# One kernel, three edits: a long filter as band matrices, a statistics instruction in the layer norm, a state scan that reads PSUM; and fewer clears of semaphores

## The edit

- The long filter: for each channel a 128 x 128 band matrix is multiplied past v (tokens on the partitions, 32 columns: 16 batches of two channels). The matrices are fetched by DMAs that read each padded filter 128 times, each row one element further on, in 8 chunks of 16 channels (2048 rows of 512 B, 1 MB each); 6 of them are issued in the layer norm ahead. The result comes out with tokens reversed in its order, is copied out of PSUM by DVE, turned by PE, and copied by ACT. The convolutions and the short filter run on DVE in halves of 8 batches, without padding; POOL has no work in this stage.
- `layernorm`: `bn_stats` and `bn_aggr` for each batch, then one instruction for each batch that subtracts and scales, on DVE and ACT.
- `scan_channels`: the input of the scan is written back into PSUM and scanned from there. Of the product of states and c DVE makes one half, POOL the other; ACT copies that half of c out of PSUM.
- `Stage`: semaphores are cleared together when over 90 are spent; the barrier at a stage's exit goes with the clear. The block inside a stage ends as before.
- The constants come in two parts, the second one with the loads of the first layer norm.

```diff
+FIRST_W = sum(CONST_AT[name][2] for name in FIRST_CONSTANTS)
 
...
+                free_spent(self.nc)
         self.ctx.close()
+def free_spent(nc):
+    nc.clear_and_free_semaphores(Stage.spent)
+    nc.all_engine_barrier()
+    Stage.spent = []
 
...
+            @block.gpsimd
+            def _(pool):
+                pool.memset(small[:], eps).then_inc(eps_ready, 1)
...
+                def count(some):
+                    for b in some:
+                        last = dve.bn_stats(out=stats[:, b], in_=x[:, b])
+                    return last
+                def aggregate(k):
+                    h = slice(HALVES[k].start, HALVES[k].stop)
+                    dve.wait_ge(counted, k + 1)
+                    for b in HALVES[k]:
+                        last = dve.bn_aggr(out=mean_var[:, :, b], in_=stats[:, b])
+                    if rms:
+                        c.link(last)
+                        c.link(dve.tensor_tensor(mean_squared[:, h], mean_var[:, 0, h], mean_var[:, 0, h], ALU.mult))
+                        last = dve.tensor_tensor(mean_var[:, 1, h], mean_var[:, 1, h], mean_squared[:, h], ALU.add)
+                    last.then_inc(summed, 1)
+                def invert(k):
+                    h = slice(HALVES[k].start, HALVES[k].stop)
                     dve.wait_ge(std_ready, k + 1)
...
+                    last = dve.reciprocal(inv[:, h], std[:, h])
+                    if not rms:
+                        c.link(last)
+                        last = dve.scalar_tensor_tensor(shift[:, h], mean_var[:, 0, h], -1.0, inv[:, h], ALU.mult, ALU.mult)
+                    last.then_inc(inverted, 1)
+                def apply(g, k):
+                    dve.wait_ge(inverted, k + 1)
+                    for b in batches(g):
+                        if rms:
+                            last = dve.tensor_scalar(xn[:, b], x[:, b], inv[:, b:b + 1], None, ALU.mult)
+                        else:
+                            last = dve.tensor_scalar(xn[:, b], x[:, b], mean_var[:, 0, b:b + 1], inv[:, b:b + 1], ALU.subtract, ALU.mult)
+                    last.then_inc(normed_by_dve, 1)
+                count(HALVES[0]).then_inc(counted, 1)
+                aggregate(0)
+                count(batches(2))
+                invert(0)
+                count(batches(3)).then_inc(counted, 1)
+                aggregate(1)
+                apply(1, 0)
+                invert(1)
+                apply(2, 1)
+                dve.wait_ge(turned, 3)
+                if scale is None:
...
+                def apply(g, k):
+                    act.wait_ge(inverted, k + 1)
+                    for b in batches(g):
+                        last = act.activation(xn[:, b], x[:, b], ACT.Identity, scale=inv[:, b:b + 1],
+                                              bias=0.0 if rms else shift[:, b:b + 1])
+                    last.then_inc(normed_by_act, 1)
+                def take(g, turn):
+                    act.wait_ge(turned, turn)
+                    act.activation(xT[:, group(g)], pt[:, g], ACT.Identity,
                                    bias=bias if bias is not None else 0.0, scale=scale if scale is not None else 1.0)
+                act.wait_ge(eps_ready, 1)
+                act.activation(unused[:], small[:], ACT.Sqrt)
+                act.wait_ge(summed, 1)
+                act.activation(std[:, 0:B // 2], mean_var[:, 1, 0:B // 2], ACT.Sqrt, bias=small[:]).then_inc(std_ready, 1)
+                apply(0, 0)
+                act.wait_ge(summed, 2)
+                act.activation(std[:, B // 2:B], mean_var[:, 1, B // 2:B], ACT.Sqrt, bias=small[:]).then_inc(std_ready, 1)
+                take(0, 1)
+                apply(3, 1)
+                take(1, 2)
+                take(3, 4)
 
...
+                sp.dma_start(K_tile[:, 0:FIRST_W], consts[:, 0:FIRST_W]).then_inc(loaded, 16)
+                sp.wait_ge(loaded, 48)
...
         load_constants(nc, K, KT[:], X[:], w["x"], w["constants"], K["ctx"], K["ctxT"], w["ctx_1024"])
...
         pick = s.sb("pick_row", [3 * 2 * N, 2, 2, P], BF16)
         p_b = s.ps("p_b", [P, 2, HALF, T])
         p_c = s.ps("p_c", [P, 2, HALF, T])
-        names = "passed picked b_ready b_used c_ready c_used decayed cleared u_ready scanned added zeroed chain"
...
+                def turn(n, j, i):
                     wait(pool, S["c_ready"], 2 * (n - 1), alone=S["passed"])
                     pool.tensor_copy(pick[:, j], bcast(ident[:, :, i, j], 2, P)).then_inc(S["picked"], 1)
-
-                def clear(n, j, i):
                     wait(pool, S["decayed"], n + 1, alone=S["passed"])
                     pool.memset(decay[:, j, :, 0:1], 0.0).then_inc(S["cleared"], 1)
...
                     if isinstance(n, int) and n == 0:
                         pool.wait_ge(S["zeroed"], 1)
                     else:
                         sum_up(n - 1, 1 - j)
 
                 def sum_up(n, j):
...
+                    wait(pool, S["c_copied"], n + 1, alone=S["passed"])
+                    wait(pool, S["scanned"], n + 1, alone=S["passed"])
+                    wait(pool, S["high_added"], n - 1, alone=S["passed"])
+                    pool.tensor_tensor(by_c_high[:, j], h[:, j, HIGH], c_high[:, j], ALU.mult).then_inc(S["high_by_c"], 1)
+                    wait(pool, S["low_by_c"], n + 1, alone=S["passed"])
+                    wait(pool, S["low_added"], n, alone=S["passed"])
+                    pool.tensor_tensor(y[:, LOW], y[:, LOW], by_c_low[:, j], ALU.add).then_inc(S["low_added"], 1)
+                    wait(pool, S["high_by_c"], n + 1, alone=S["passed"])
+                    wait(pool, S["high_added"], n, alone=S["passed"])
...
                 def turn(n, j, i):
                     wait(pe, S["picked"], n + 1)
...
+                    wait(pe, S["scanned"], n)
+                    spread(p_b, 0, pick[:, j, 0], S["b_ready"])
+                    spread(p_b, 1, pick[:, j, 0], S["b_ready"])
+                    wait(pe, S["c_copied"], n)
+                    spread(p_c, 1, pick[:, j, 1], S["c_ready"])
+                    wait(pe, S["low_by_c"], n)
+                    spread(p_c, 0, pick[:, j, 1], S["c_ready"])
                 first_then_loop(pe, N, turn)
 
...
                     wait(act, S["scanned"], n - 1)
                     act.activation(decay[:, j], delta, ACT.Exp, scale=a2[:, i, j:j + 1]).then_inc(S["decayed"], 1)
+                    wait(act, S["c_ready"], 2 * n + 1)
+                    wait(act, S["high_by_c"], n - 1)
...
+                    for hf, half in enumerate((LOW, HIGH)):
                         wait(dve, S["b_ready"], 2 * n + hf + 1)
-                        dve.tensor_tensor(halves(hc[:, j])[hf], halves(u)[hf], p_b[:, hf], ALU.mult).then_inc(S["b_used"], 1)
-                    wait(dve, S["b_used"], 2 * n + 2)
+                        dve.tensor_tensor(p_b[:, hf], u[:, half], p_b[:, hf], ALU.mult).then_inc(S["input_ready"], 1)
+                    wait(dve, S["input_ready"], 2 * n + 2)
                     wait(dve, S["cleared"], n + 1)
-                    wait(dve, S["c_used"], 2 * n)
-                    dve.tensor_tensor_scan(h[:].rearrange(flat), decay[:, j].rearrange(flat), hc[:, j].rearrange(flat), 0.0,
+                    wait(dve, S["low_by_c"], n - 1)
+                    wait(dve, S["high_by_c"], n - 1)
+                    dve.tensor_tensor_scan(h[:, j].rearrange(flat), decay[:, j].rearrange(flat), p_b[:].rearrange("p f b t -> p (f b t)"), 0.0,
                                            ALU.mult, ALU.add).then_inc(S["scanned"], 1)
                     wait(dve, S["scanned"], n + 1)
-                    for hf in range(2):
-                        wait(dve, S["c_ready"], 2 * n + hf + 1)
-                        dve.tensor_tensor(halves(hc[:, j])[hf], halves(h)[hf], p_c[:, hf], ALU.mult).then_inc(S["c_used"], 1)
+                    wait(dve, S["c_ready"], 2 * n + 2)
+                    wait(dve, S["low_added"], n - 1)
+                    dve.tensor_tensor(by_c_low[:, j], h[:, j, LOW], p_c[:, 0], ALU.mult).then_inc(S["low_by_c"], 1)
                 first_then_loop(dve, N, turn)
 
...
     return ap.rearrange("t b (h d) -> t (b h) d", d=DH)
 
 
...
+def fetch_filters(sp, w, filters, arrived, chunk):
+    source = w["L2_attn_fir_long"]
+    window = bass.AP(tensor=source.tensor, offset=source.offset + FIR_CHUNK * chunk * 2 * T,
+                     ap=[[1, T], [2 * T, FIR_CHUNK], [1, T]])
+    sp.dma_start(filters[:, chunk % FIR_BUFFERS], window).then_inc(arrived[chunk % FIR_BUFFERS], 16)
...
+        pf = s.ps("p_filtered", [P, 4, 4, T])
         S = {n: s.sem("taps_" + n) for n in
-             "padded projected copied convolved active diag_ready filtered_ready filtered turned turned_copied chain "
-             "product pool_added".split()}
+             "projected copied convolved active turned turned_copied long_ready long_taken filtered chain".split()}
...
+            @block.sync
+            def _(sp):
```

(164 more changed lines are left out.)

266 lines of the change are left out of this document (80 added, 186 removed).

## What the kernel has to compute

```python
def _layernorm(x, axis=-1, eps=1e-05):
    m = jnp.mean(x, axis=axis, keepdims=True)
    v = jnp.var(x, axis=axis, keepdims=True)
    return (x - m) / jnp.sqrt(v + eps)

# L2_attn: depthwise causal filters over the 128 tokens, one per channel
q = _silu(_causal_dwconv(x @ Wq, conv_q))      # 4 taps, the same for k and v
f_short = _fir(v, fir_short)                   # 5 taps
f_long = _fir(v, fir_long)                     # 64 taps

# L3_attn: 16 states for each of 128 channels, over 128 tokens
def step(h, t):
    d_t, b_t, c_t, x_t = t
    dA = jnp.exp(d_t[:, :, None] * A)
    dBx = d_t[:, :, None] * b_t[:, None, :] * x_t[:, :, None]
    h = dA * h + dBx
    y = jnp.einsum('bhn,bn->bh', h, c_t)
    return (h, y)
```

## Baseline

| what | before |
|---|---|
| median of the timed runs | 2916.93 us |
| the profiled execution, its own time | 2910.43 us |
| span of its trace | 2908.6 us |
| mean granted clock of PE | 0.771 |
| busy: PE, DVE, ACT, POOL | 1957.6, 1763.9, 935.9, 908.4 us |
| executions of `layernorm` (two of them without the mean) | 16 |
| exits of a `Stage` (events on line 192) | 57 |
| first instruction that needs the constants starts at | 15.81 us |

### Profiler output for the unedited kernel

How to read it: one execution, slowest core, us unless ns; L and a number is a source line. 1 busy time by engine, 2 the same in 40 slices (tenths; PEclk the granted TensorE clock), 3 DMA queues, 4 the chain that set the end, 5 groups by cost and what they waited for, 6 DMA issues and landing times. The chain is left out here.

```text
span 2908.6 us, 33076 instructions
## 1 busy us (share of the span) xinstructions
PE 1957.6 (67%) x12121; PEld 1429.9 (49%) x12121; DVE 1763.9 (61%) x2622; ACT 935.9 (32%) x1426; POOL 908.4 (31%) x650
## 2 busy tenths in 40 slices
PE   5957879877669958299999343665566332501898
PEld 3543458734468833189898112333345101401787
DVE  4753464434555469865655535899534798488644
ACT  3532342233323343111110224778422311400332
POOL 1204313333123329011100223667310485200333
PEclk9957989979869979598988675566578555855899
DMA  1000000000000000000000000000010000000000
GB/s 64 2 2 1 1 12 23 16 1 1 6 13 17 17 6 0 0 1 1 1 0 1 0 0 6 1 1 1 2 58 3 0 0 7 9 1 9 23 23 26
DMA packets 42405, 25.80 MB, mean 9 GB/s; under 512 B 13288, under 2 KB 40587, under 8 KB 42123
## 3 DMA queue, kind: packets, MB, share of 16 engines
q1 hardware_dynamic: 39952, 22.64, 2.8%
q10 hardware_dynamic: 2299, 1.12, 0.2%
HBM read 21.39 MB, written 1.05 MB: 8 GB/s over the span
## 5 line engine op out<-in xcount | busy, mean ns | idle before, releaser
L1936 POOL TENSOR_TENSOR x_residual<-x_residual,gated 128x512 f32<-128x512 f32 x112 | 147.2, 1315 | 346.4 <-DVE gated L1874 314.9
L1796 PEld LDWEIGHTS p_out<-w_out,hidden 128*128 128x128 f32 x1792 | 216.5, 191 | 11.7 <-issue 4.1
L1796 PE MATMUL p_out<-w_out,hidden 128*128 128x128 f32 x1792 | 217.2, 275 | 0.0
L971 DVE TENSOR_REDUCE row_max<-p_scores 128x8 f32<-128x1024 f32 x96 | 113.1, 1219 | 157.6 <-PE p_scores L897 157.6
L1460 DVE TENSOR_REDUCE excess_and_count<-excess_and_sign 128x32 f32<-128x2496 f32 x64 | 175.8, 2748 | 35.6 <-ACT excess_and_sign L1508 35.1
L1332 POOL TENSOR_TENSOR over_threshold<-over_threshold,threshold_step 128x1232 f32<-128x1232 f32 x64 | 143.9, 2249 | 95.0 <-DVE threshold_step L1464 95.0
L1017 ACT ACTIVATE probs_transposed<-p_scoresT 128x512 f32<-128x512 f32 x192 | 110.3, 602 | 196.2 <-PE p_scoresT L905 196.2
L1898 DVE SCALAR_TENSOR_TENSOR hidden<-p_mul,b_mul,activated 128x512 f32<-128x512 f32 x144 | 106.4, 750 | 94.4 <-ACT activated L1854 69.1
L308 PE MATMUL ln_transposed<-constants,x_normed 128*128 128x128 f32 x224 | 51.0, 422 | 161.1 <-DVE x_normed L288 161.1
L1854 ACT ACTIVATE activated<-p_in,b_in 128x512 f32<-128x512 f32 x144 | 97.4, 687 | 178.8 <-PE p_in L212 170.0
L1874 DVE TENSOR_TENSOR gated<-p_out,gates 128x512 f32<-128x512 f32 x104 | 72.0, 693 | 103.0 <-PE p_out L1796 103.0
(11 more groups left out here) (570 smaller groups left out, 5196.8 us busy)
## 6 DMA issues: line engine op xcount, KB each, us to landing
constants<-in_constants SPq DMA_DIRECT2D x1, 2515.0 KB
w_in_and_mul<-in_L_ffn_w SPq DMA_DIRECT2D x16, 128.0 KB, 2.1
w_in_and_mul<-in_L_ffn_W SPq DMA_DIRECT2D x16, 128.0 KB, 2.2
w_in<-in_L_ffn_w SPq DMA_DIRECT2D x8, 256.0 KB, 5.5
w_out<-in_L_ffn_w SPq DMA_DIRECT2D x8, 256.0 KB, 6.1
w_in_and_mul<-in_L_ffn_rw SPq DMA_DIRECT2D x16, 128.0 KB, 2.1
w_out<-in_L_ffn_w SPq DMA_DIRECT2D x8, 128.0 KB, 2.3
w_out<-in_L_ffn_Wo SPq DMA_DIRECT2D x8, 128.0 KB, 2.2
```

The costliest lines, as they stand in the source:

```text
L971: dve.tensor_reduce(top[:, n % 2, 8 * half:8 * half + 8], p_s[:, 2 * half:2 * half + 2].rearrange("p r h k -> p (r h) k"), AX.X, ALU.max). ...
L1796: last = pe.matmul(py[:, u % 2, t], hid[:, u % 2, c, t * P:(t + 1) * P], wo[:, e % 2, c], start=c == 0, stop=c == NC - 1)
L1936: pool.tensor_tensor(part, part, gated[:, u % 2], ALU.add).then_inc(S["added"], 1)
```

## Forecast, written ahead of the run

Stages summed without overlap, PE the new bound of the filter stage: 110 for filters - 5 for fetch issues + 43 layer norm + 35 scan + 20 exits + 8 start = 211 us gain, so 2706 us, 8 in 10 between 2660 and 2765.

## Timing with the edit

Change in run time: -6.6%.

The changed kernel takes 2722.09 us (median of four runs, 2715.57 to 2733.27), before it was 2916.67 us in the same session. The ratio is 0.9337, with a 95% interval of 0.9302 to 0.9372: 194.6 us less. Its runs spread by 0.65%, those of before by 0.07%, so differences of a few microseconds are read from the traces, stage by stage. The experiments further down were timed in two later sessions, in which the kernel of before took 2920.26 us (the first four experiments) and 2917.84 us (the last two). The changed kernel was not timed again there, so a difference between it and an experiment by the medians is good to some 5 to 10 us only.

What follows compares the result with a forecast made beforehand.

Steps and rivals of the forecast that it cites:

- The filters: Filter stage of 183.10 us: long filter leaves DVE, stage becomes 73 us; gain 110 us, less 5 us for fetch issues.
- The size of the PE work: Filter stage: 128 band products, each about as long as a turn, and 96 turns give some 50 us on PE.
- DVE's share: Filter stage: convolutions, short filter and eight copies out of PSUM stay on DVE, 45 us, with POOL no longer beside it.
- The issues of the fetches: Layer norm ahead of the filters: issuing the fetches may lengthen it by 5 us; the eight fetches land under the stage.
- DVE and POOL exclude each other: State scan: scan and POOL's additions or cast exclude each other; the scan's last 4.3 of 5.71 us wait for POOL's additions.
- The scan: State scan: fed from PSUM, with one product off DVE, a state falls from 10.54 to 8.3 us; gain 35 us over 16.
- The layer norm: Layer norms of 12.70 us: two DVE passes less leave about 9.3 us; 3.3 us each in thirteen places, 43 us.
- the exits: Stage exits: about half of a 0.77 us idle time goes at some 49 of 57 exits, 20 us.
- The start: Start of the kernel: loading part of the constants later gives 8 us.

Runs made afterwards that it cites:

- the first four experiments: Old filters in changed kernel 2834.82 us; old kernel without POOL taps 2890.87; changed kernel with scan input in SBUF 2773.98, with seven fetches issued in filter stage 2709.26.
- the last two: Changed kernel with a semaphore clear and barrier at every exit, 2745.51 us; changed kernel with the old layer norm, 2748.47 us.

## Afterwards

### Why the prediction was right, and where its steps were not

The forecast was 2706 us, in a range from 2660 to 2765; 2722.09 was measured, 194.6 us less than before where 211 were forecast. The main cause of the gain is that the 64-tap filter left DVE and POOL for PE: with the filters of before put back alone, the changed kernel took 2834.8 us instead of 2722.1. Other parts, each put back alone, cost 52 (the scan's input in SBUF again, one run), 26 (the old layer norm) and 23 us (a clear of semaphores at every exit); these are runs of one edit each, timed in other sessions, and needn't add up to the total.

**The filters: 105 us forecast, 109.6 measured, by luck: two errors cancel.** The forecast had PE as the new bound, with a stage of 73 us, and 5 us for the fetches. The stage took 59.0 us, but 17 us of waiting went ahead of it, from the end of the layer norm to the first work of PE.

- The size of the PE work was wrong: a band product was priced like a turn (a transpose) of 128 x 128, 0.22 us, taken from a stretch of the old trace where the granted clock was 0.50 to 0.54, and then a clock near 0.77 was put on top. At full clock a turn starts 0.11 us after the last one. 16 products, 32 records, took 1.25 us there: on the mean some 31 ns from start to start of a record and 63 ns a product. All 128 products took 9.8 us, where some 29 had been set down. Their outputs are 32 partitions wide and go round four groups of columns. The projections of the same stage use the whole width, and their records start 0.43 us apart for 512 columns, 0.11 for 128. The Trainium skill, "TensorE: Matmul & The Clock Gate", Part 3 on packing small matmuls, says that products placed in distinct parts of the array run at the same time; the trace agrees, with 31 against 110 ns. So PE was busy for 40.7 of 59.0 us, at a clock of 0.85, and DVE, at 49.2, stayed the fuller engine. DVE's share had been estimated at 45 us. 5.9 of its 49.2 us are the stretch of instructions that ran beside band products; no run tells what in these products causes it.
- The issues of the fetches were priced at 5 us, with no row for an issue of this size. In a row of six of 1 MB each, the first took 0.43 us, the second 1.51 and the last four 3.5 to 3.8 us each; each fetch landed 9 to 11 us after its issue began. So SyncE ran no more than two or three fetches ahead of the transfers. Since a stage can't end before SyncE has issued, all compute engines waited 17.2 us. With all but one fetch issued in the filter stage itself, this gap was 1.8 us and the kernel took 2709.3 us.

**Why taps had been so dear on DVE.** The forecast took it that DVE and POOL exclude each other. In the kernel of before, with POOL's 14 taps given to DVE, a tap took 1.28 us instead of 2.15 on the mean, and the kernel 2890.9 us instead of 2920.3 in the same session: less time with more work on the bound engine. Contention had made the 64 taps 56 us longer (132.6 us instead of 76.6 at the pace of the taps without POOL); giving 28 more to DVE cost 33.5 of that, and the last addition, of 2.3 us, went, so the stage became 24.9 us shorter. The rest of the 109.6 us came with the move of the taps to PE.

**The scan: 35 us forecast, 33.6 measured, with the mechanism right.** A state fell from 10.54 to 8.22 us, and the 16 of them from 174.4 to 140.8 us, as the first had been shorter before. With the scan's input moved back to SBUF and nothing else, a scan took 5.34 or 7.5 us instead of 4.42 once POOL had additions to make, a state 11.49 us, the 16 states 189.5 us, and the kernel 2774.0 us in one run. That also shows the new split of the product with c, with a third instruction of 2.35 us on POOL, would have lost time against the old one without the move to PSUM: 11.49 against 10.54 us a state. How much the PSUM input would bring with the old split was not run. The Trainium skill, "GPSIMD Engine Reference", in its table of properties, has POOL's SBUF interfaces shared with VectorE, with contention where a DVE instruction has two SBUF inputs. The traces agree: taps and scans with both inputs in SBUF were stretched beside POOL, while the product of u and p_b, and the scan over p_b, each with one input in PSUM, ran beside POOL at their plain 1.2 and 4.42 us.

**The layer norm: 43 us forecast, 35.9 by the traces, and 26.4 as the kernel's loss with the old one put back. This step failed, in size and in what it left out.** It took 3.3 us off each of thirteen, by two passes less on DVE. By the traces it was 2.7, on fourteen: the end of a layer norm hangs on ACT, whose four scalings of one batch take 1.65 us (0.41 us each), and on one more turn and copy behind them; DVE is busy for only 7.8 of 10.2 us. The two without the mean got 0.6 and 0.9 us longer, since they now compute a mean they don't need and had no pass to save. And 5.9 us were given back behind three layer norms, where the next stage waits for what SyncE still issues or awaits: the longer layer norm had hidden them. With the old layer norm alone put back these gaps shrank from 2.82, 17.15 and 1.26 us to 0.26, 14.82 and 0.26, the layer norms were 35.0 us longer, and the kernel 26.4 us slower.

**Exits and start.** 20 us were forecast for the exits, from half of one idle time of 0.77 us, with no row for the half. An exit without a clear saved 0.44 us (0.69 to 0.25), over 57 exits 25 us. But what the forecast left out is the clear that is still made whenever over 90 semaphores are spent: there are seven, and each costs some 1.2 us (gaps of 1.47 to 1.62 instead of 0.25 us), 8.5 in all. That leaves an estimate of 16.5 us. With every exit clearing again the kernel took 2745.5 us, 23.4 us more by the medians and 19.8 by the ratios to the kernel of before of each session. The start was forecast at 8 us earlier: the first layer norm starts 6.2 us earlier (13.15 against 19.32), but its end now waits 2.6 us longer than it need, for the constants that were put off. That leaves 3.6 of the 8.

**What is left.** By the traces, filters 109.6, scan 33.6, layer norms 35.9, start 6.2 and exits 15.6 (one of their 16.5 us lies in the filter figure) make 200.9, less 3.6 for two waits behind layer norms outside the filter stage: 197.3 against 194.8. So the forecast's 211 is too high mainly by the layer norms, with their waits, and by the exits. The missing 2.5 us can be the clock of PE. In the feed-forward part of L2 (L2_ffn) the same 32 products of the gate took 4.67 us at a granted clock of 0.77 before, and 6.96 us at 0.50 (1.2 GHz) after. In both kernels PE had just done the turns of the layer norm, and the gap behind ACT's last copy was 1.26 us after and 0.69 before. Over that feed-forward stage the clock was 0.81 instead of 0.84, over the first 34 to 36 us of the one after L3_attn 0.81 instead of 0.95. That the shifts of the clock follow from the change was not tested. Runs of the changed kernel differ by 18 us among themselves.

### What to carry to other kernels

An engine that helps can cost more than it carries: look in the profile for instructions of one form whose durations fall in two heaps, see which engine runs beside the slow ones, and move one operand of these to PSUM (that worked for the scan), or leave the helper out (that worked for the taps). Where a cost is paid in batches, as the clears of semaphores are here, price the batch too: 1.2 us each. A prefetch in a stage whose end waits for the issuing engine must be small enough to be issued in that stage; issue the rest behind the barrier. When a stage gets shorter, ask what it had hidden, transfers and their issues first.

### What the runs showed of the hardware that had not been expected

- Issues of DMAs in a row took 0.43 and 1.51 us for the first two of 1 MB, in 512-byte rows, then 3.5 to 3.8 us each at 268 GB/s: about the pace of the bytes.
- A POOL instruction that reads SBUF and met a DVE scan from SBUF lasted until the scan was over: a cast of 0.40 us took 4.52, an addition of 2.35 us took 6.48. The other way round a DVE tap of 1.27 us beside a POOL addition took up to 3.38, and a scan of 4.42 up to 7.51.
- Products of 128 x 32 by 128 columns in fp32, going round four groups of columns, followed each other in 63 ns on the mean, two records each, at full clock.
- Beside these products, DVE and ACT instructions were stretched though POOL had no work: a DVE tap of 1.26 us took up to 2.86, an ACT copy of 0.57 us up to 1.22. What causes it was not tested.
